# A selective scan inside a fused block: its input product by ScalarE, its sum over states by transposing TensorE, its output product by GpSimd

### What does this kernel compute?

```python
xz = x @ W_in
xp, z = jnp.split(xz, 2, axis=-1)
xc = silu(conv3(xp) + conv_b)            # over time, one filter a channel
x_dbl = xc @ W_x
dt_in, Bm, Cm = x_dbl[..., :R], x_dbl[..., R:R + S], x_dbl[..., R + S:]
dt = jax.nn.softplus(dt_in @ W_dt + b_dt)
A = -jnp.exp(A_log)
def step(h, ins):                        # h: (1, d, S)
    u_t, dt_t, B_t, C_t = ins
    dA = jnp.exp(dt_t[:, :, None] * A)
    h = dA * h + dt_t[:, :, None] * B_t[:, None, :] * u_t[:, :, None]
    y_t = jnp.einsum('bds,bs->bd', h, C_t)
    return (h, y_t)
_, yT = lax.scan(step, h0, xsT)
y = jnp.swapaxes(yT, 0, 1) + xc * D
y = y * jax.nn.silu(z)
return y @ W_out
```

### What was edited?

ScalarE now also multiplies by B: dt * u is transposed once, so that time is on the partitions, and then B for one state is a scale of one number for each partition (`scale`). TensorE transposes these products back into PSUM, four transposes for each step (`turn_drive`), and the scan reads them there as its drive; the decay lies in SBUF, in three buffers. GpSimd does the product with C in all 128 steps (`weigh`). TensorE sums the weighted states by fp32 transposes that accumulate in PSUM, with time on partitions, again four for each step (`sum_turned`); the term xc * D is made by GpSimd and summed in the same way. z is made with time on partitions, so that one VectorE operation gates the sum in PSUM (`gate_y`); the gated result is transposed back (`turn_inner`) for W_out. Only the rows of C are broadcast from DRAM. The state ends are carried by VectorE, once for each state.

The core of the diff:

```diff
...
+        sp = cursor(rings_at, rings_at + 12 * TOK)
+        states = sp.tile("states", [P, CT, HALF])
+        state = [states[:, i] for i in range(CT)]
+        decay = [sp.tile("decay2", [P, HALF])[:]]
+        rows = [sp.tile("rows0", [P, HALF])]
         sp = cursor(xn_at + 4 * TOK, xnT_at)
-        weighted += [sp.tile(f"weighted{i}", [P, HALF])[:] for i in (1, 2)]
+        decay = [sp.tile(f"decay{i}", [P, HALF])[:] for i in range(2)] + decay
+        sp = cursor(rings_at + 12 * TOK, rings_at + 28 * TOK)
+        HB = HALF // P
+        scaledT = [sp.tile(f"scaledT{i}", [P, HB, DI]) for i in range(2)]
+        scaledT.append(cursor(keep.at, keep.at + 8 * TOK).tile("scaledT2", [P, HB, DI]))
+        dtuT = [cursor(at).tile(f"dtuT{i}", [P, CT, TOK])[:, :, HALF:TOK] for i, at in enumerate((raws, inner_at))]
+        gated_y = dtu[:, :, 0:HALF]
+        sp = cursor(rings_at + 28 * TOK, rings_end)
+        weighted = [sp.tile(f"weighted{i}", [P, HALF])[:] for i in range(CT)]
+        drive = [psum[:, 4 + i] for i in range(2)]
...
                 for n in range(NB):
+                    if m >= CT:
+                        t = NB * (m - CT) + n
+                        mm = product(e, psum[:, xz_slot(m) + n], [
+                            (cut(xnT, slice(None), k, slice(t * P, (t + 1) * P)),
+                             cut(win, slice(None), k, slice(DI, 2 * DI))) for k in range(KD)])
+                        continue
...
+            def turn_bc():
+                e.wait_ge(bc_copied, 1)
+                for t in range(NT):
+                    mm = e.transpose(psum[:, 5, t * NS:(t + 1) * NS], bc[0:NS, t * P:(t + 1) * P], ident[0:NS, 0:NS])
+                mm.then_inc(bc_turned, 1)
+            def turn_dtu(c):
+                e.wait_ge(dtu_done, c + 1)
+                for k in range(HB):
+                    mm = e.transpose(psum[:, k, c * P:(c + 1) * P], dtu[:, c, k * P:(k + 1) * P], ident[:])
+                mm.then_inc(dtu_turned, 1)
...
+            def turn_drive(j):
+                s, c = divmod(j, CT)
+                if c == 0:
+                    e.wait_ge(scaled, HB * (s + 1))
+                if j == 1:
+                    e.wait_ge(bct_copied, 1)
+                if j >= 2:
+                    e.wait_ge(scanned, j - 1)
+                for k in range(HB):
+                    mm = e.transpose(drive[j % 2][:, k * P:(k + 1) * P], scaledT[s % 3][:, k, c * P:(c + 1) * P], ident[:])
+                mm.then_inc(drive_done, 1)
+            def sum_turned(src, c, first=False, last=False):
+                for k in range(HB):
+                    mm = e.matmul(psum[:, k, c * P:(c + 1) * P], src[:, k * P:(k + 1) * P], ident[:],
+                                  start=first, stop=last, is_transpose=True)
+                return mm
+            def sum_state(j):
+                s, c = divmod(j, CT)
+                e.wait_ge(weighed, j + 1)
+                if j == 0:
+                    e.wait_ge(dtu_copied[0], HB)
+                if j == CT * NS:
+                    e.wait_ge(inner_f, HB)
+                sum_turned(weighted[c], c, j % (CT * NS) == 0, j % (CT * NS) == CT * NS - 1).then_inc(y_added, 1)
+            def sum_skip(half, c):
+                e.wait_ge(skipped, CT * half + c + 1)
+                sum_turned(dtu[:, c, half * HALF:(half + 1) * HALF], c)
...
-            for j in sum_order:
+            for c in range(CT):
+                turn_dtu(c)
+            turn_drive(0)
+            turn_drive(1)
+            for j in range(STEPS):
                 s, c = divmod(j, CT)
...
+                if j + 2 < STEPS:
+                    turn_drive(j + 2)
+                if j >= LAG:
+                    sum_state(j - LAG)
+                if s % NS == 8:
+                    sum_skip(s // NS, c)
+                if j in BACK:
+                    turn_inner(e, BACK[j])
+                if j in TURNS:
+                    turn_dtu_late(TURNS[j])
                 if c == CT - 2 and NS + 4 <= s < NS + 8:
                     way_out(e, s - NS - 4)
                 if c == CT - 2 and s == NS + 10:
                     turn_normed(e, 1, 0)
                 if c == CT - 2 and s == NS + 11:
                     turn_normed(e, 1, 1)
+            for j in range(STEPS - LAG, STEPS):
+                sum_state(j)
+            turn_inner(e, 4)
+            turn_inner(e, 5)
+        def turn_inner(e, i):
+            e.wait_ge(inner_f, i + 1)
...
+            for c in range(CT):
+                mm = e.transpose(psum[:, 6 + i % 2, c * P:(c + 1) * P], gated_y[:, i % HB, c * P:(c + 1) * P], ident[:])
+            mm.then_inc(inner_turned, 1)
...
             def decay_of(j):
                 s, c = divmod(j, CT)
                 half = s // NS
-                if j >= 2:
-                    e.wait_ge(scanned, j - 1)
-                nc.scalar.activation(decay[j % 2], dt[:, c, half * HALF:(half + 1) * HALF], ACT.Exp,
+                if j >= 3:
+                    e.wait_ge(scanned, j - 2)
+                nc.scalar.activation(decay[j % 3], dt[:, c, half * HALF:(half + 1) * HALF], ACT.Exp,
                                      scale=aneg[:, c, s % NS:s % NS + 1]).then_inc(decay_done, 1)
...
+            def scale(q):
+                s, k = divmod(q, HB)
+                half, n = divmod(s, NS)
+                if s == 0:
+                    e.wait_ge(dtu_turned, CT)
+                    e.wait_ge(bct_copied, 1)
+                elif s < NS:
+                    e.wait_ge(dtu_copied[0], k + 1)
+                else:
+                    e.wait_ge(dtu_copied[1], k + 1)
+                if s >= 3:
+                    e.wait_ge(drive_done, CT * (s - 2))
+                src = psum[:, k] if s == 0 else dtuT[half][:, k]
+                nc.scalar.activation(scaledT[s % 3][:, k], src, ACT.Copy,
+                                     scale=bct[:, half * HB + k, n:n + 1]).then_inc(scaled, 1)
+            def copy_late(k):
+                e.wait_ge(dtu_turned, CT + k + 1)
+                nc.scalar.activation(dtuT[1][:, k], psum[:, 6 + k % 2], ACT.Copy).then_inc(dtu_copied[1], 1)
             e.wait_ge(relu_done, CT)
             e.wait_ge(dt_done, CT)
             e.wait_ge(small_done, 2)
...
+            e.wait_ge(idx_cast, NBUILD)
             decay_of(0)
             decay_of(1)
-            e.wait_ge(weight_lo, NBUILD)
-            c_copy(0)
-            for j in range(2 * CT * NS):
+            for k in range(HB):
+                scale(k)
+            decay_of(2)
+            for k in range(HB):
+                scale(HB + k)
+            for j in range(STEPS):
                 s, c = divmod(j, CT)
...
+                if j + 3 < STEPS:
+                    decay_of(j + 3)
+                if j + 2 * HB < HB * 2 * NS:
+                    scale(j + 2 * HB)
+                if j - 1 in TURNS:
+                    copy_late(TURNS[j - 1])
+                if j - 1 in BACK:
+                    inner_high(e, BACK[j - 1])
                 if c == 0 and s in (NS + 11, NS + 12):
                     turned_high(e, 1, s - NS - 11)
...
+            e.wait_ge(scaled, HB * 2 * NS)
+            inner_high(e, 4)
+            inner_high(e, 5)
+        def inner_views(i):
+            src = psum[:, 6 + i % 2].rearrange("p (c t) -> p c t", t=P)
+            return src, [t[:, :, i * P:(i + 1) * P] for t in inner]
+        def inner_high(e, i):
+            e.wait_ge(inner_turned, i + 1)
+            src, dst = inner_views(i)
+            nc.scalar.activation(dst[0], src, ACT.Copy).then_inc(inner_hi, 1)
...
+            for k in range(HB):
+                e.wait_ge(scaled, k + 1)
+                nc.vector.tensor_copy(dtuT[0][:, k], psum[:, k]).then_inc(dtu_copied[0], 1)
             def scan(j):
                 s, c = divmod(j, CT)
                 e.wait_ge(decay_done, j + 1)
                 e.wait_ge(drive_done, j + 1)
...
+                if j >= CT:
+                    e.wait_ge(weighed, j - CT + 1)
+                if CT <= j < CT * NS + CT:
+                    e.wait_ge(carried, s)
                 start = 0.0
                 if s >= NS:
-                    e.wait_ge(carried, j - CT * NS + 1)
                     start = carry[:, c, s - NS:s - NS + 1]
-                nc.vector.tensor_tensor_scan(state[j % 4], decay[j % 2], drive[j % 4], start,
+                nc.vector.tensor_tensor_scan(state[c], decay[j % 3], drive[j % 2], start,
                                              ALU.mult, ALU.add).then_inc(scanned, 1)
...
+            def carry_states(s):
+                e.wait_ge(scanned, CT * (s + 1))
+                nc.vector.tensor_copy(carry[:, :, s], states[:, :, HALF - 1]).then_inc(carried, 1)
+            def gate_y(k, half):
+                e.wait_ge(y_added, CT * NS * (half + 1))
+                nc.vector.scalar_tensor_tensor(out=gated_y[:, k], in0=psum[:, k], scalar=0.5, in1=sz2[:, half * HB + k],
+                                               op0=ALU.mult, op1=ALU.mult).then_inc(inner_f, 1)
```

(183 more changed lines are left out.)

65 lines of the change are left out of this document (9 added, 56 removed).

### What did one profiled run look like?

How to read it: one execution, slowest core, us unless ns; L and a number is a source line. 1 busy time by engine, 2 the same in 40 slices (tenths; PEclk the granted TensorE clock), 3 DMA queues, 4 the chain that set the end, 5 groups by cost and what they waited for, 6 DMA issues and landing times.

```text
span 984.0 us, 14756 instructions
## 1 busy us (share of the span) xinstructions
PE 839.9 (85%) x5200; PEld 647.4 (66%) x5200; DVE 712.3 (72%) x1205; ACT 475.4 (48%) x952; POOL 517.7 (53%) x548
## 2 busy tenths in 40 slices
PE   4878467666675799899889999999999999997897
PEld 3556122222332267688789999999999999996686
DVE  6996998899889886555676666676666666666642
ACT  5667445554434432210456565656555565653221
POOL 4230789998988826025364555556555555533000
PEclk9999688897897899799999999999999999999897
DMA  7443812241122103016511111100111111102000
GB/s 248 159 132 111 288 57 76 65 111 54 55 64 65 43 24 105 1 43 246 193 44 33 44 33 44 34 27 18 33 43 34 44 33 44 69 2 112 4 22 21
DMA packets 33639, 70.78 MB, mean 72 GB/s; under 512 B 2656, under 2 KB 15744, under 8 KB 33056
## 3 DMA queue, kind: packets, MB, share of 16 engines
q1 hardware_dynamic: 33568, 69.85, 22.0%
HBM read 56.05 MB, written 13.80 MB: 71 GB/s over the span
## 4 chain that ended last, share of the span: by engine, by line
PE 57%; DVE 8%; POOL 6%; issue 3%; ACT 2%; DVEq 0%; POOLq 0%; ACTq 0%
PE psum L293 17%; PE psum L294 16%; PE psum L295 16%; PE psum L861 6%; POOL drive L1832 4%; PE psum L709 2%; POOL pool_weighted L1820 1%; DVE state L1437 1%; DVE neg_max L1593 1%; PE psum L848 1%; DVE hid_lo L1560 1%; DVE oT_lo L1614 1%; ACT probs L1158 1%; DVE f_tanh L1515 1%; ACT oT_hi L1177 1%
## 5 line engine op out<-in xcount | busy, mean ns | idle before, releaser
L1727 POOL TENSOR_SCALAR probs<-probs,row_inv 128x128 f32<-128x128 f32 (+7 forms) x128 | 96.2, 751 | 182.7 <-DVE row_inv L1600 182.5
L709 PE MATMUL psum<-weighted,ident 128*128 128x512 f32 x172 | 110.5, 735 | 88.5 <-DVE weighted L1446 83.9
L1832 POOL TENSOR_TENSOR drive<-dtu,rows 128x512 f32<-128x512 f32 x128 | 162.2, 1292 | 42.3 <-DMA rows<-bc_dram 39.0
L1064 ACT ACTIVATE psum<-dt,aneg 128x512 f32<-128x512 f32 x128 | 88.3, 691 | 120.5 <-DVE state L1437 118.5
L709 PEld LDWEIGHTS psum<-weighted,ident 128*128 128x128 f32 x172 | 31.9, 219 | 163.3 <-DVE weighted L1446 143.0
L1171 ACT ACTIVATE pT_hi<-psum 128x512 fp32r<-128x512 f32 (+1 forms) x192 | 87.3, 490 | 104.1 <-PE psum L861 103.8
L1608 DVE TENSOR_TENSOR pT_lo<-psum,pT_hi 128x512 fp32r<-128x512 f32 (+1 forms) x192 | 100.5, 551 | 11.2 <-ACT pT_hi L1171 9.8
L1158 ACT ACTIVATE probs<-psum,neg_max 128x128 f32<-128x128 f32 (+7 forms) x128 | 95.1, 743 | 21.6 <-DVE neg_max L1593 18.8
L1593 DVE TENSOR_REDUCE neg_max<-psum 128x1 f32<-128x128 f32 (+7 forms) x128 | 95.5, 746 | 9.2 <-PE psum L848 9.1
L861 PE MATMUL psum<-ident,probs 128*128 128x128 f32 x576 | 85.4, 275 | 6.5 <-DVE pT_lo L1608 5.8
L293 PE MATMUL psum<-pT_hi,v_hi 128*128 128x256 f32 x320 | 89.1, 278 | 1.6 <-DVE pT_lo L1608 1.6
(11 more groups left out here) (179 smaller groups left out, 2323.4 us busy)
## 6 DMA issues: line engine op xcount, KB each, us to landing
rows<-bc_dram SPq DMA_DIRECT2D x32, 512.0 KB, 4.8
xn<-q_dram SPq DMA_DIRECT2D x16, 512.0 KB, 4.2
idx<-in_indices SPq DMA_DIRECT2D x8, 688.0 KB, 4.3
wq_raw<-in_Wq SPq DMA_DIRECT2D x8, 512.0 KB, 3.7
q_dram<-qstage SPq DMA_DIRECT2D x1, 4096.0 KB, 12.6
q_dram<-qstage SPq DMA_DIRECT2D x1, 3072.0 KB, 12.6
wgu_hi<-wgu_dram SPq DMA_DIRECT2D x2, 1376.0 KB, 6.9
wgu_lo<-wgu_dram SPq DMA_DIRECT2D x2, 1376.0 KB, 8.2
```

The source lines that it names most:

```text
L709: e.matmul(psum[:, c], ident[:], src, start=s % NS == 0, stop=s % NS == NS - 1).then_inc(y_added, 1)
L1064: nc.scalar.activation(decay[j % 2], dt[:, c, half * HALF:(half + 1) * HALF], ACT.Exp, scale=aneg[:, c, s % NS:s % NS + 1]).then_inc(decay ...
L1727: nc.gpsimd.tensor_scalar(pr, pr, row_inv[:, h, i:i + 1], 0.0, ALU.mult, ALU.add).then_inc(normed, 1)
L1832: nc.gpsimd.tensor_tensor(drive[j % 4], dtu[:, c, half * HALF:(half + 1) * HALF], b_row[s % 3], ALU.mult).then_inc(drive_done, 1)
```

### How long did it take before?

| | before |
|---|---|
| time, median of 3 (lowest to highest) | 982.17 us (980.02 to 986.28) |
| profiled execution: its own time, its span | 985.78 us, 984.0 us |
| busy over the span: TensorE, VectorE, GpSimd, ScalarE | 839.9, 712.3, 517.7, 475.4 us |
| first and last scan begin | 104.3 us, past 343.6 us |

### What was expected?

It took GpSimd and VectorE, both nearly full and waiting for each other in the scan stage, as the bound: 982 - 47 (stage) + 4 (start) - 2 (end) = 937 us, 8 times in 10 between 917 and 966.

### What happened to the run time?

The kernel now needs 5.4% less time.

The changed kernel takes 931.2 us (median of 4 runs, 926.34 to 935.44) against 981.1 us for the kernel before on the same chip: a ratio of 0.946 with a 95% interval of 0.943 to 0.950. Its profiled execution took 935.44 us, with a span of 933.6 us. Two of the four runs had a mean granted TensorE clock of 0.978 and 0.977 (926.34 and 928.51 us) and two of 0.967 and 0.963 (933.9 and 935.44 us), and the profile is of the slowest.

What follows compares the result with a forecast made beforehand.

Steps and rivals of the forecast that it cites:

- both engines relieved, and the stage alone pays: Selective scan: drive products leave GpSimd, C products leave VectorE; stage 194 us, 47 less; all behind it merely moves forward.
- a step at 1.40 us: Each of 128 scan steps, four engines near 1.3 us with buffers between them: 1.40 us a step, 179 us.
- 15 us for the pieces between steps: Second half of the scan stage, 17 us longer than the first before: pieces done between steps keep 15 us.
- the start 4 us later: Start of the scan stage: some 4 us later, as first drives need transposes, four scalings and transposes again.
- an end 2 us shorter: End of the scan stage: gains some 2 us as the gate reads the sums directly.
- ScalarE as the longest of the four: Scan step: ScalarE's decay of 0.69 us plus a scaling priced like it, 1.38 us, longest of four engines.
- scans were priced at 1.27 us: Scan step on VectorE: one scan of 1.27 us, with no C product left there.
- TensorE at the lower clock: Scan stage: transposes and hand-overs at the lower level, about 2.0 us a step, 256 plus 15 us, kernel about 1014 us.

### Why was the prediction right, and where a step of it was off?

**The main cause.** The scan stage of 128 steps was held by two engines that were both nearly full, and the change took work from both: the 86 C products of 0.66 us from VectorE, and the 128 drive products of 1.29 us from GpSimd, against 86 more C products there. The drives went to ScalarE, which had been idle for half the stage, and to TensorE. From the start of the first scan to the end of the last, the stage fell from 242.3 to 188.1 us, and its step in the steady part of the first half to 1.30 us. Both reliefs were needed. With the changed kernel's VectorE loaded with 86 products of that size again, it took 972 us (two runs), 42 us of the gain gone; with GpSimd loaded with 42 products more, 170 as before, it took 979 us, 49 us gone; both costs are by the ratios to the kernel before. In each the stage grew to 226 to 228 us, with the loaded engine busy for 217 to 219 of them. These runs add the work of before beside the changed kernel; they do not restore its order.

**Right: both engines relieved, and the stage alone pays.** The prediction read the busy times of the stage as the bound and priced a step at 1.40 us plus 15 us for the pieces between steps, 194 us in all, 47 us less; 188.1 us were measured, 54.2 us less. It put the start 4 us later, as the first drives need transposes, four scalings and transposes again; 4.5 us were measured, with the scalings from 105.16, the transposes from 107.63 and the first scan at 108.86 us. It came to 937 us; 931.2 us were measured.

**Not borne out: an end 2 us shorter.** The prediction let the end gain some 2 us, since the gate reads the sums directly. From the end of the last scan to the transposes of the next layer norm the changed kernel takes 22.95 us against 21.35: GpSimd's last products end at 299.05, 2.1 us behind the last scan, and the gate begins at 299.81. What lies behind the stage is 0.6 us shorter in all, by the work that follows those transposes and is the same in both kernels (613.7 against 616.0 us); in the four variants of the changed kernel it took 608.1 to 614.9 us. The 2.4 us less that the stretches show come from cutting one kernel at the start of its last scan and the other behind its end. The term is small beside the 50 us of the change.

**Off: ScalarE as the longest of the four.** The prediction added two ScalarE operations of 0.69 us to 1.38 us and built its step of 1.40 us on that. In the changed kernel each lasts 0.71 us, but they overlap: they start 0.61 to 0.62 us apart, and the pair costs 1.23 us. With the scaling cut to one of 512 columns from the fourth state on, the time was 926 us, with a ratio to the kernel before of 0.943 against 0.946, which can't be told apart, and a state took 5.20 us instead of 5.21. What sets the step in the first half is VectorE: four scans in 4.55 us and a carry of some 0.5 us with its hand-overs. GpSimd is close behind with 4.99 us, and at the end of the second half it is the longer one, with 13 products in 16.07 us without a gap against 13 scans in 15.33 us. The mistake cost little, as all of these are nearly equal, but a plan to relieve ScalarE next would have gained some 3 us by these runs, if anything.

**Off, in both directions: the terms of the sum.** The scans were priced at 1.27 us and also overlap, four in 4.55 us, and with the carry the steady step was 1.30 and not 1.40 us: 13 us less in 128 steps. In return the pieces that break the steady run cost more than the 15 us allowed: 188.1 - 128 x 1.30 is about 22 us, some of it in the first half, where one carry alone took 4.02 us. So the two errors cancel by half, which was luck. The 15 us themselves came from halves cut at the start of a scan, with 63 steps in the first; at equal numbers of steps the second half was 14.7 us longer than the first, not 17.

**Did not come true: TensorE at the lower clock.** The prediction feared some 2.0 us a step if the eight transposes and their hand-overs ran at the lower of TensorE's two levels throughout. The granted clock of the stage rose instead, from 0.85 and 0.83 in its halves to 0.93 and 0.95 of full speed, in a stage in which TensorE got more to do; from 165 to 200 us, where it ran nothing but transposes, it was 1.00. In the steady part four transposes last 0.66 us, the next four start 0.5 us after the first, and the scans waited for TensorE only 3.9 us in the whole stage. The price feared was not far off, only its condition didn't hold: from 160.2 to 163.2 us, soon after TensorE had waited 3.17 us for VectorE behind the carry of 4.02 us, the granted clock was 0.50, the lower level, and four transposes began 0.85 us after the four before, which makes 1.7 us for eight without hand-overs.

### What carries over to other kernels?

Where two engines are both nearly full and hand work to each other, relieving one gives little (here 4 us of 53 with VectorE alone relieved, 11 us with GpSimd alone); look for the engines that are idle in that stage and move work off both at once. Price a run of operations on one engine by the distance of their starts, not by the mean duration of one. When several engines then stand within a tenth of each other, look for small operations on the fullest of them that last longer than their size: here sixteen copies of four elements a partition were worth some 8 us, 7 of them in the first half of the stage.

### What did the runs show of the hardware?

A copy of four fp32 elements a partition on VectorE took 0.17 to 4.02 us, depending on what GpSimd was doing. The longest one, from the timelines of VectorE and GpSimd in the changed kernel:

```profile
148.97 4.55 DVE L1529 TENSOR_TENSOR_SCAN states<-decay,psum 128x512 f32<-128x512 f32 x4
153.56 4.02 DVE L1534 COPY carry<-states 128x4 f32<-128x4 f32 x1
157.71 3.44 DVE L1529 TENSOR_TENSOR_SCAN states<-decay,psum 128x512 f32<-128x512 f32 x3
```

```profile
151.93 0.70 POOL L1891 TENSOR_SCALAR dtu<-xc,small_t 128x512 f32<-128x512 f32 x1
152.59 4.96 POOL L1901 TENSOR_TENSOR weighted<-states,rows 128x512 f32<-128x512 f32 x4
159.01 3.77 POOL L1901 TENSOR_TENSOR weighted<-states,rows 128x512 f32<-128x512 f32 x3 [1.46 <-DVE states L1529]
```

GpSimd was four products behind and ran them without a gap from 152.59 to 157.55 us; the copy began at 153.56 and ended at 157.58, as soon as GpSimd stopped. With GpSimd loaded with 42 more products the copies took up to 6.46 us. In the changed kernel the copies of 0.17 us began while no product ran. Those of the steady part take some 0.5 us and end with the product that runs when they begin, although the next product follows without a gap. The copy from 184.41 to 184.90 lies between these two:

```profile
183.59 1.29 POOL L1901 TENSOR_TENSOR weighted<-states,rows 128x512 f32<-128x512 f32 x1
...
184.82 1.29 POOL L1901 TENSOR_TENSOR weighted<-states,rows 128x512 f32<-128x512 f32 x1
```

Why the copy of 4.02 us was passed over at the ends of three products, and this one at none, is not shown. The scans in between, with one operand in SBUF and one in PSUM, ran beside the same GpSimd products at 4.55 us for four. With the copy replaced by a maximum over one element, of the same elements and at the same place, each took 0.16 us and the kernel 8 us less.

The Trainium skill, on the page "SBUF — State Buffer" in the section "Who interferes with whom", tells of a pair of SBUF ports that VectorE and GpSimd share under an exclusive lock: a copy can run in a mode that takes the pair, and a reduction on this chip never contends. The trace agrees, with 4.02 us for the copy that met a busy GpSimd and 0.16 us for every reduction; the runs show the times, not the ports. The page also says that whoever issues first holds the pair "for the whole instruction"; here the copy of 4.02 us did not get in between the GpSimd products that followed each other without a gap, but came after the last of them, while the copies of 0.5 us did get in after the first.

ScalarE's operations on 512 columns overlap by 0.1 us when nothing holds them, 0.71 us long and 0.61 to 0.62 us apart. The Trainium skill, on the page "ScalarE: Activation LUTs" in the section "What ACT_TABLE_LOAD costs", states an overlap of about 93 ns for operations back to back, and the trace agrees with its 0.1 us.
